# A scan kernel on eight cores: VectorE's delta multiply and gate later in the slot, TensorE's exponents ahead of two sums

**Profile.** One profiled execution on the slowest core, in us unless ns is written; L12 is line 12 of the kernel. 1 busy time (PEld: TensorE's weight loads), 2 busy tenths in 40 slices (PEclk: granted clock), 3 DMA queues, 4 the chain that ended last, 5 costly groups with the idle time before them and its releaser, 6 DMA issues.

```text
span 3248.2 us, 51371 instructions; the slowest of 8 cores (3220.5 to 3248.2 us)
## 1 busy us (share of the span) xinstructions
PE 2589.4 (80%) x12640; PEld 1269.3 (39%) x12640; DVE 2868.4 (88%) x2956; ACT 2423.7 (75%) x3828; POOL 2695.0 (83%) x1220
## 2 busy tenths in 40 slices
PE   6457767878887888878888888888888888867786
PEld 2112223433443344433443334433444334432365
DVE  5567888899989999899999999999999999988874
ACT  3546765688877887688877888788877888766745
POOL 1678998889888998899989898989889898988850
PEclk9667877999999999999999999999999999977898
DMA  7778766755485555755566555755466555663450
GB/s 152 183 168 166 185 143 181 201 156 167 142 214 177 176 149 162 201 176 161 157 197 185 169 160 161 218 168 173 142 214 176 172 157 163 199 181 114 127 184 27
DMA packets 417841, 544.39 MB, mean 168 GB/s; under 512 B 45937, under 2 KB 334606, under 8 KB 412626
## 3 DMA queue, kind: packets, MB, share of 16 engines
q1 hardware_dynamic: 404690, 513.76, 53.3%
q0 software_dynamic: 12864, 27.34, 6.1%
HBM read 406.31 MB, written 176.69 MB: 179 GB/s over the span
## 4 chain that ended last, share of the span: by engine, by line
DVE 23%; PE 23%; issue 19%; POOL 14%; ACT 11%; DMA 7%; SPq 2%; DVEq 1%; ACTq 0%; POOLq 0%
DVE s_hall L1327 20%; PE p_d L651 14%; POOL s_hb L1526 10%; PE p_Y L651 5%; ACT s_dec L971 4%; POOL s_sp L1517 4%; PE p_e L651 3%; DMA dl_rows<-s_sp 2%; ACT L971 2%; DMA s_wb<-wout_bf 1%; DVE s_mix L1398 1%; DMA s_wx<-wx_bf 1%; SPq L432 1%; DVE s_stat L1375 1%; ACT L1052 1%
## 5 line engine op out<-in xcount | busy, mean ns | idle before, releaser
L1526 POOL TENSOR_TENSOR s_hb<-s_hall,s_brep 128x1024 fp32r<-128x1024 f32 x1024 | 2396.8, 2365 | 318.2 <-DVE s_hall L1327 255.6
L1327 DVE TENSOR_TENSOR_SCAN s_hall<-s_dec,s_state,p_B 128x512 f32<-128x512 f32 x2048 | 2454.8, 1258 | 125.1 <-ACT s_dec L971 62.0
L971 ACT ACTIVATE s_dec<-p_e 128x1024 f32<-128x1024 f32 x1024 | 1045.7, 1021 | 522.3 <-PE p_e L651 496.8
L651 PE MATMUL p_Y<-s_hb,s_sel 128*128 128x512 f32 x2048 | 823.1, 491 | 220.5 <-POOL s_hb L1526 217.5
L651 PE MATMUL p_e<-s_x,s_wx 64*128 64x512 bf16 x2048 | 425.4, 407 | 280.3 <-ACT s_dec L971 210.5
L651 PEld LDWEIGHTS p_Y<-s_hb,s_sel 128*128 128x128 f32 x2048 | 368.4, 209 | 428.4 <-issue 398.0
L651 PEld LDWEIGHTS p_e<-s_x,s_wx 64*128 64x128 bf16 x2048 | 113.6, 93 | 684.2 <-issue 684.2
L1517 POOL TENSOR_TENSOR s_sp<-s_f,s_sp 128x1026 bf16<-128x1026 f32 x128 | 272.4, 2128 | 97.5 <-ACT s_sp L1009 93.2
L651 PE MATMUL p_d<-s_xbf,s_wz 128*128 128x512 bf16 x1024 | 302.2, 397 | 0.7 <-DVE s_mix L1398 0.2
L651 PE MATMUL p_d<-s_xbf,s_win 128*128 128x512 bf16 x896 | 267.7, 403 | 4.3 <-ACT s_u L1045 2.8
L971 ACT ACT_TABLE_LOAD x128 | 164.2, 1283 | 48.0 <-PE p_e L651 43.1
(11 more groups left out here) (126 smaller groups left out, 2753.2 us busy)
## 6 DMA issues: line engine op xcount, KB each, us to landing
s_x<-dl_rows SPq DMA_DIRECT2D x512, 256.0 KB, 4.7
dl_rows<-s_sp SPq DMA_DIRECT2D x128, 512.0 KB, 3.0
dl_rows<-s_sp SPq DMA_DIRECT2D x256, 256.0 KB, 3.5
s_wz<-win_bf SPq DMA_DIRECT2D x128, 256.0 KB, 6.0
s_wx<-wx_bf SPq DMA_DIRECT2D x128, 256.0 KB, 4.9
s_win<-win_bf SPq DMA_DIRECT2D x112, 256.0 KB, 4.3
s_wb<-wout_bf SPq DMA_DIRECT2D x15, 1024.0 KB, 7.8
s_wkb<-wv_bf SPq DMA_DIRECT2D x30, 512.0 KB, 6.1
```

The lines of the kernel that those rows point to most:

```text
L651: return pe.matmul(out, lhsT, rhs, start=first, stop=last, skip_group_check=True)
L971: act.activation(flat(dec_of(P)), p_e[:], AF.Exp).then_inc(a_exp, 1)
L1327: dve.tensor_tensor_scan(out=h_of(g, p)[:, j, :], data0=dec_of(P)[:, j, :], data1=p_B[:], initial=s_state[:, i:i + 1], op0=OP.mult, op1=OP ...
L1526: pool.tensor_tensor(out=s_hb[P % 3][:], in0=h_of(g, p)[:], in1=s_brep[g // KE % 2][:].unsqueeze(1).to_broadcast([128, 2, TC]), op=OP.mult ...
```

**Old kernel.**

| what | value |
|---|---|
| time of the profiled execution | 3249.79 us |
| its span, slowest of the 8 cores | 3248.2 us |
| spans of the 8 cores | 3220.5 to 3248.2 us |
| DVE (VectorE) busy | 2868.4 us, 88% |
| POOL (GpSimd) busy | 2695.0 us, 83% |
| PE (TensorE) busy | 2589.4 us, 80% |
| ACT (ScalarE) busy | 2423.7 us, 75% |
| chain that ended last | DVE 23%, PE 23%, issue 19%, POOL 14%, ACT 11%, DMA 7% |
| largest links of the chain | DVE `s_hall` L1327 20%, PE `p_d` L651 14%, POOL `s_hb` L1526 10% |

**Computes.**

```python
def step(h, inp):
    d_t, b_t = inp                                   # delta [2048], B [16]
    h = jnp.exp(A * d_t[..., None]) * h + d_t[..., None] * b_t[:, None, :]
    y = jnp.einsum('bdn,bn->bd', h, b_t)
    return (h, y)
_, ys = lax.scan(step, h0, (delta.transpose(1, 0, 2), Bmat.transpose(1, 0, 2)))
y = ys.transpose(1, 0, 2) + u * D_param
y = y * _silu(z)
return jnp.einsum('bld,ed->ble', y, out_w) + out_b
# then x = layernorm(x + that), x = layernorm(x + ffn(x))
```

**Patch.** VectorE: the delta multiply moves from ahead of the scans of pair 2 to behind them; the gate moves from between the two scans of pair 2 to between the two scans of pair 3. TensorE: at the head of the slot, exponents 0 and 1 (of a window of 8 that runs two pairs ahead) are issued ahead of the sums of pairs 6 and 7, exponents 2 ahead of the skip, exponents 4 ahead of the sum of pair 2, and several shares of dense work move a little. ScalarE: in the slots with m = 12 the silus follow the last decay instead of preceding it. No instruction is added or removed.

```diff
 # TensorE, head of slot g
+            next_e(0)
+            upto(0.03)
             if 1 <= g <= TILES:
                 state_sum(g - 1, 6)
-            next_e(0)
             upto(0.05)
+            next_e(1)
+            upto(0.12)
             if 1 <= g <= TILES:
                 state_sum(g - 1, 7)
-            upto(0.1)
-            next_e(1)
-            upto(0.17)
+            upto(0.18)
+            next_e(2)
+            upto(0.26)
             if 1 <= g <= TILES:
                 skip(g - 1)
-            upto(0.18)
-            next_e(2)
             upto(0.28)
             next_e(3)
-            upto(0.3)
+            upto(0.34)
             given += held
             if live(c):
                 state_sum(g, 0)
-            upto(0.32)
+            upto(0.36)
             if live(c):
                 state_sum(g, 1)
-            upto(0.4)
+            upto(0.42)
+            next_e(4)
+            upto(0.44)
             if live(c):
                 state_sum(g, 2)
-            next_e(4)
             upto(0.56)
 # ScalarE, end of slot
-            if 6 <= m <= 12:
+            if 6 <= m <= 11:
                 silus()
             exp(7)
-            if 1 <= m <= 5:
+            if 1 <= m <= 5 or m == 12:
                 silus()
 # VectorE
             if early:
                 mixes(c, m, 0, 0)
-            if 1 <= g <= TILES:
-                times_delta(g - 1)
             if on:
                 scans(g, 2, (0,))
             if early:
                 mixes(c, m, 0, 1)
+            if on:
+                scans(g, 2, (1,))
+            if 1 <= g <= TILES:
+                times_delta(g - 1)
+            if on:
+                scans(g, 3, (0,))
             if 1 <= g <= TILES:
                 gate(g - 1)
             if on:
-                scans(g, 2, (1,))
+                scans(g, 3, (1,))
             ...
-            if on:
-                scans(g, 3)
```

**After the run.** Run time went up by 2.2%.

The kernel became slower: 3314.33 us (median of 4 runs), a ratio to the kernel before of 1.0215, 95% interval 1.0169 to 1.0261. That it became slower is clear; whether by more than 2% the interval leaves open. 3190 us was forecast. In some runs the cores of a die had a lower clock and took clearly longer; the ratios leave such runs out, and where a profile is of such a run, a core of the other die is shown. The profiled execution took 3304.03 us; the spans of its cores are 3280.4 to 3302.5 us.

A forecast was written before the change was run, and what follows sets the result against it. VectorE was taken to bound the slots, closely followed by GpSimd (20.9 us a slot). Of 80 us of waits removed (75 multiply, 5 gate), two thirds count: 3243 - 53 = 3190 us, 8 times in 10 between 3140 and 3245 us.

The forecast's parts named there:

- The multiply's wait goes away: VectorE's delta multiply, behind the scans of pair 2, no longer waits for TensorE's last sum: 75 of 89.6 us go.
- The gate's wait stays as it was: VectorE's gate still has one scan between it and the multiply: its 36.8 us wait for the skip stays, perhaps 5 less.
- No work is added or removed: Whole kernel: the change only reorders instructions, so the work stays the same; no time was put on this.
- Two thirds of the wait removed arrives as time: Of 80 us, 53 arrive; slots without mixes have little slack over GpSimd's 20.9 us, and decays and kept states take some.
- The strongest way to the other side: TensorE's exponents and VectorE's later gate delay sums; GpSimd loses 0.6 us in each of 128 slots: 3320 us; no own chance.
- slower by over 2%: Whole kernel: the outcome of a time more than 2% above the kernel before, given a chance of 0.10.
- half on the exponents: TensorE's exponents ahead of sums 6 and 7 hold it until ScalarE empties their one buffer; no separate size or chance.
- half on the gate: VectorE's gate, later by 1.7 us, holds back the first sum, so s_hb comes free late for GpSimd; no separate chance.

**Why the prediction was wrong.**

The kernel became 2.15% slower (3314 us, interval of the ratio 1.0169 to 1.0261), where 3190 us and a range of 3140 to 3245 us had been given.

**The main cause** is an instruction that the diff moved without seeming to. VectorE's first mix, 0.7 us, stood between pair 2 and pair 3 of the scans. When the multiply and the gate were woven into pairs 2 and 3, it fell behind pair 3. TensorE's next dense product (the product of the mixed input with the weights `s_wkb`) needs it, so TensorE stood about 2 us in 29 places (57.5 us), and behind that product in its queue stood the first sum and the exponents from which ScalarE makes the next decays; VectorE itself then waited 2.24 us for a decay at the head of the next slot. With only that mix put back behind the multiply, ahead of pair 3, the ratio fell from 1.0215 to 1.0048.

**The second cause** is the head of TensorE's slot: exponents 0 now stand ahead of the sum of pair 6 and wait, 2.94 us in one slot read, for ScalarE to empty their one buffer. TensorE's waits of this kind grew from 209.3 to 360.6 us. Put alone into the kernel before, exponents 0 and 1 ahead of these sums gave a ratio of 1.0329. In the changed kernel they cost less: with the sums of pairs 6 and 7 put back ahead of exponents 0 and 1 the ratio was 1.0114. With the mix and these sums both put back it was 0.9942; the two single edits add up to 0.9947.

Step by step:

- *The multiply's wait goes away with the scans of pair 2 ahead of it.* Right in kind, a little over in size: 75 us were to go, and the wait fell by 64 us, from 96.4 to 32.4 us on core 1. It was 5.8 us once both causes were cured.
- *The gate's wait stays as it was, since one scan still stands between.* Nearly: it grew by 11 us (40.5 us before, 51.9 after). With both causes cured it was 13.4 us.
- *No work is added or removed.* True, and the step that failed is what was drawn from it: that the new order costs nothing, so that the sum held gains alone. I followed the multiply, the gate and the exponents through the diff, and took everything else on VectorE to stay where it was. The mixes did not. The sum needed a term for what TensorE waits on after the reorder, and by the runs that term is 1.67%, about 54 us for the mix, and another 1.0%, about 33 us, for the exponents at the head.
- *Two thirds of the wait removed arrives as time (53 us of 80).* Wrong in size also where nothing stood in the way. The prediction named the waits that would take some of it, for decays and kept states, but not how much. With both causes cured, 117.7 us of waits at the multiply and the gate were gone and the ratio was 0.9942, about 19 us; on the core read chunk by chunk, the gain lay in the first and the last chunk, and chunks 2 to 6 had none. VectorE's waits for decays and kept states had grown by 112.8 us. In the slots with m = 8 to 11 a wait of 0.7 us at the multiply turned into one of 0.8 us for a decay. So ScalarE's decays came hardly earlier than the multiply's wait had let VectorE ask for them.
- *The strongest way to the other side: exponents hold TensorE, the later gate holds the first sum, GpSimd loses 0.6 us a slot, 3320 us.* The time was met within 6 us, but by luck: the larger part of the loss came from the mix, which this rival doesn't name. Its half on the exponents was right in kind (1.0%), and slower by over 2% was given one chance in ten. The half on the gate was not the cause: with the gate later by a further 0.7 us and the mix in place, the kernel was 1.7% faster. But the lateness is real where TensorE isn't prepared for it. With VectorE's part alone the ratio was 1.0510, and TensorE's skip term then waited for the multiply in 122 places (215.5 us).

The profile offered a false lead: GpSimd waiting 225 us for `p_Y`, the largest new idle time among the engines that had bounded the kernel. The Trainium skill, Perfetto Trace Analysis, section Optimization Strategy, says that a gap which repeats on the engine that should be saturated can mean too few buffers. Here the time did not follow it: with the first sums moved ahead of the waiting product that wait fell from 210.4 to 77.8 us on one core, and the ratio was 1.0206. In the slots with late mixes that move did give back about 4 of 9 us a chunk, but the decays stayed late, and other slots lost as much as those gained.

**What to carry to other kernels.**

When instructions of an in-order engine are rearranged, list everything that ends up on the other side of what moved, and for each the first instruction on another engine that needs it and what stands behind that one in its queue. A wait taken away is worth at most the distance to the next-latest input of the same engine: look up how late the others (decays, kept states) come before counting it. And judge a cure by the time, not by the wait that it removes.

**What the runs showed of the hardware.**

TensorE's matmuls started in program order in every stretch read here, so a product that waited for a 0.7 us mix also held sums and exponents whose inputs were there. The Trainium skill states it (PSUM — Partial Sum Buffer, section Engine vs sequencer instructions: the queues of ScalarE, VectorE and GpSimd are strict FIFO, and matmuls start in program order); the trace agrees, with 2.33 us of standing ahead of the first sum.

The clock fell behind a stall at the head of a slot. Two stretches of the changed kernel's core 1 (stretch, length, busy us of TensorE, its weight loads, VectorE, ScalarE, GpSimd, then the granted clock, DMA share and GB/s):

```profile
1695.40:1698.70 3.30, 0.40 (x3) 0.12 (x2) 1.07 (x1) 3.26 (x6) 3.30 (x2) 0.90 0.58 173
1698.70:1702.00 3.30, 3.26 (x13) 1.89 (x14) 2.53 (x3) 1.51 (x2) 1.04 (x2) 0.50 0.95 257
```

After 2.94 us without a matmul the granted clock was 0.50 (1.2 GHz), and a pair of exponents took 0.61 us instead of 0.39, just when the late sums were due. Over the whole span the slowest core was granted 0.896 in the changed kernel and also with the mix back, which was 1.7% faster; with only the sums put back ahead it was granted 0.911, and with both edits back 0.915, as before the change (0.916). So the clock doesn't explain the main loss, and its fall goes with the order at the head; how much of the head's 1.0% is the lower clock and how much the wait itself was not separated.
